# A two-MoE transformer kernel: the attention's input norm in groups of two, two and three times four batches, with its statistics one tile every second step, and inverse roots on GpSimd

## What was changed

- The norm ahead of attention is made in five groups (`NEXT`): tiles 0 to 3, 4 to 7, then three groups of eight. The first needs only two combined batches; batches 2 and 3 are combined by VectorE in the attention's start, where group 1 is normalised too. Batch 2's transpose moves into body 0.
- VectorE's statistics of groups 2 to 4 are made one tile every second step in bodies 0, 4 and 8, each pair after its batch is combined; in bodies 1, 5 and 9 only the merge is left.
- For all groups but the first `next_` and the last `post_` one, GpSimd computes (variance + eps)^-0.5 with a power operation, in place of ScalarE's square root and VectorE's reciprocal.
- GpSimd's gathers are issued in another order: at most one batch ahead of the combines within a group of four, and eight in a row at a group's beginning.
- The routing of the first part of the second expert stage is spread over steps of bodies 11 and 12, and its rank matmul is two steps later. Of the first group's scatters, those of two tiles stay ahead of the rows of group 2 (four before) and those of the last four tiles go behind its low part.
- Tokens are laid out with consecutive rows in one partition, so loads and stores of x, and loads of expert results at the end, have longer contiguous pieces.

```diff
--- before.py
+++ after.py
...
+    NEXT = ((0, 4), (4, 4), (8, 8), (16, 8), (24, 8))
...
-        xd = x.rearrange("b (c p) d -> p (b c) d", p=P)
-        od = out.rearrange("b (c p) d -> p (b c) d", p=P)
+        xd = x.rearrange("b (p c) d -> p b (c d)", p=P)
+        od = out.rearrange("b (p c) d -> p b (c d)", p=P)
+        xrows = xres[:, :, :].rearrange("p (b c) d -> p b (c d)", c=CB)
...
-                 11: {0: ("P", 4), 6: ("P", 5), 8: ("P", 6), 11: ("P", 7), 13: ("gate", 7)}, 12: {6: ("rank", 0)},
+                 11: {0: ("P", 4), 6: ("P", 5), 8: ("P", 6), 11: ("P", 7), 13: ("gate", 7)}, 12: {8: ("rank", 0)},
...
-                kinds = names(b, output, ahead, project, output and project)
-                group = (b + GB - 1) // GB if b % GB == 1 and b < LAST - 2 else None
-                split = (b - 1) // GB + 1 + ((b - 1) % GB > 0) if b > 0 else None
+                kinds = names(b, output, ahead, project, project)
+                group = b // GB + 2 if b % GB == 1 and b < LAST - 2 else None
+                split = sum(t <= CB * (b + 2) for t, _ in NEXT)
...
-                ys = ytok_dram.rearrange("(k t p) d -> k p t d", k=TOPK, p=P)
+                ys = ytok_dram.rearrange("(k p t) d -> k p t d", k=TOPK, p=P)
...
-            pool.iota(idt_i[:, :], pattern=[[P, T]], base=0, channel_multiplier=1)
+            pool.iota(idt_i[:, :], pattern=[[1, T]], base=0, channel_multiplier=T)
...
+            def root(t, n):
+                link(pool.tensor_scalar(varx[:, 0:n], var[:, ds(t, n)], 1.0 / (D * XS * XS), 1e-5 / (XS * XS),
+                                        ALU.mult, ALU.add))
+                return pool.tensor_tensor(rstd[:, ds(t, n)], varx[:, 0:n], nhalf[:, 0:n], ALU.pow)
+
+            def next_root(g):
+                pool.wait_ge(Next.var, g + 1)
+                root(*NEXT[g]).then_inc(Next.rstd, 1)
+
             def next_rows(g):
+                first, n = NEXT[g]
                 pool.wait_ge(Next.lo, g)
+                next_root(g)
                 pool.wait_ge(Next.rstd, g + 1)
-                for j in range(GT):
-                    t = GT * g + j
+                for j in range(n):
+                    t = first + j
                     last = pool.tensor_scalar(xnb[:, j, :], xres[:, t, :], mean[:, t:t + 1], rstd[:, t:t + 1],
                                               ALU.subtract, ALU.mult)
                 last.then_inc(Next.norm, 1)
                 pool.wait_ge(Next.hi, g + 1)
-                h = group(hl, g)
+                h = next_group(hl, g)
                 pool.tensor_tensor(h[:, :, D:2 * D], xnb, h[:, :, 0:D], ALU.subtract).then_inc(Next.lo, 1)
 
             def post_rows(g):
-                pool.wait_ge(Post.rstd, g + 1)
+                pool.wait_ge(Post.var, g + 1)
+                link(root(GT * g, GT))
...
             moe_rows()
             for f in range(4):
+                if f == 2:
+                    pool.wait_ge(moe[0].ygath[1], 64)
                 fetch_y(f)
             pool.memset(negmax, 0.0).then_inc(Att.zeroed, 1)
-            for f in range(4, 8):
-                pool.wait_ge(moe[0].last, 2 * (f - 3))
-                fetch_y(f)
+            pool.wait_ge(moe[0].last, 2)
+            fetch_y(4)
+            next_root(1)
             pool.wait_ge(moe[0].y, 2 + NBLK + NS)
-            for g in range(1, NG):
-                for f in range(GB * g, GB * (g + 1)):
+            for g in range(2, len(NEXT)):
+                first = NEXT[g][0] // CB
+                for f in range(first, first + GB):
+                    if f == first and g > 2:
+                        pool.wait_ge(Next.combined, f - 7)
+                        fetch_y(f)
+                    if f + 1 < first + GB:
+                        if f < 7:
+                            pool.wait_ge(moe[0].last, 2 * (f - 2))
+                        else:
+                            pool.wait_ge(Next.combined, f - 6)
+                        fetch_y(f + 1)
                     combine(f)
-                    if g + 1 < NG:
-                        pool.wait_ge(Next.combined, f - 3)
-                        fetch_y(f + 4)
                 next_rows(g)
-                if g == NG - 2:
+                if g == 3:
                     post_rows(0)
                     post_lo(0)
             post_rows(1)
             post_lo(1)
             sum_first()
             place_first()
-            post_send(0, GT // 2)
+            post_send(0, GT // 4)
             post_rows(2)
+            post_send(GT // 4, GT // 2)
+            post_lo(2)
             post_send(GT // 2, GT)
-            post_lo(2)
...
             def next_turns():
-                for b in range(3):
-                    pe.wait_ge(Next.lo, 1)
-                    if b >= 2:
-                        pe.wait_ge(Next.xT, b - 1)
+                pe.wait_ge(Next.lo, 1)
+                for b in range(2):
                     for c in range(CB):
                         for h in range(2):
                             o = c * 2 * P + h * P
-                            last = pe.transpose(TB[b % 2][:, o:o + P],
+                            last = pe.transpose(TB[b][:, o:o + P],
...
-                    if s == 3 and body.group is not None:
-                        next_std(body.group)
-                    if s == 3 and body.var is not None:
-                        post_std(body.var)
...
                 values(body1, 0)
                 qk_hi(body1)
+                next_hi(1)
                 for name in STACKS:
                     stack(body1, name, 1)
...
-                    for f in range(GB):
+                    for f in range(2):
                         if f == 0:
                             dve.wait_ge(m.y, 2 + NBLK + SA)
                         combine_gathered(f)
-                        if SA + 2 + f < NS:
-                            result_shared(SA + 2 + f)
+                        result_shared(SA + 2 + f)
...
             def next_stats(g):
-                t = GT * g
-                for j in range(GT):
+                t, n = NEXT[g]
+                dve.wait_ge(moe[0].last, t + n)
+                for j in range(n):
                     last = dve.bn_stats(stats[:, ds(t + j, 1), :], xres[:, ds(t + j, 1), :])
                 last.then_inc(Next.stats, 1)
 
+            def next_tile(g, j):
+                first, n = NEXT[g]
+                if j % CB == 0:
+                    dve.wait_ge(Next.combined, (first + j) // CB - 3)
+                done = dve.bn_stats(stats[:, ds(first + j, 1), :], xres[:, ds(first + j, 1), :])
+                if j == n - 1:
+                    done.then_inc(Next.stats, 1)
...
+            def next_rows(g):
+                first, n = NEXT[g]
+                dve.wait_ge(Next.rstd, g + 1)
+                for j in range(n):
+                    t = first + j
+                    last = dve.tensor_scalar(xnb[:, j, :], xres[:, t, :], mean[:, t:t + 1], rstd[:, t:t + 1],
+                                             ALU.subtract, ALU.mult)
+                last.then_inc(Next.norm, 1)
+
+            def next_lo(g):
+                dve.wait_ge(Next.hi, g + 1)
+                h = next_group(hl, g)
+                dve.tensor_tensor(h[:, :, D:2 * D], xnb[:, 0:NEXT[g][1], :], h[:, :, 0:D], ALU.subtract)\
+                    .then_inc(Next.lo, 1)
+
             def next_first():
-                dve.wait_ge(moe[0].last, CB * GB)
                 next_stats(0)
                 next_var(0)
                 next_rstd(0)
-                dve.wait_ge(Next.rstd, 1)
-                for t in range(GT):
-                    last = dve.tensor_scalar(xnb[:, t, :], xres[:, t, :], mean[:, t:t + 1], rstd[:, t:t + 1],
-                                             ALU.subtract, ALU.mult)
-                last.then_inc(Next.norm, 1)
-                dve.wait_ge(Next.hi, 1)
-                h = group(hl, 0)
-                dve.tensor_tensor(h[:, :, D:2 * D], xnb, h[:, :, 0:D], ALU.subtract).then_inc(Next.lo, 1)
+                next_rows(0)
+                next_lo(0)
...
-                    if body.group is not None:
-                        if s == 0:
-                            dve.wait_ge(Next.combined, GB * body.group)
-                            next_stats(body.group)
-                        if s == 1:
-                            next_var(body.group)
-                        if s == 5:
-                            next_rstd(body.group)
-                    if body.var is not None and s == 2:
+                    if b in (0, 4, 8) and s % 2 == 0:
+                        next_tile(b // GB + 2, s // 2)
+                    if body.group is not None and s == 0:
+                        next_var(body.group)
+                    if body.var is not None and s == 4:
                         post_var(body.var)
-                    if body.var is not None and s == 5:
-                        post_rstd(body.var)
...
+                    if (b, s) == (11, 14):
```

(125 more changed lines are left out.)

47 lines of the change are left out of this document (20 added, 27 removed).

## The computation

```python
x = x + attn_a(layernorm(x))   # Q,K L2-normalised; Q * mean over rows of (K * V)
x = x + ffn(layernorm(x))      # shared MLP + 8 experts of 512, top 2 of a softmax router
x = x + attn_b(layernorm(x))   # 16 heads of 8: softmax(q k^T / sqrt(8)) v, then out_w, out_b
x = x + ffn(layernorm(x))      # the same router, experts and shared MLP again
# ffn(x) = x + sh_mlp(x) + sum over the two chosen experts e of weight_e * expert_e(x)
```

## Baseline

| | before |
|---|---|
| median of 3 runs | 842.72 us (842.4 to 845.43) |
| profiled execution: own time, span | 845.18 us, 843.4 us |
| busy PE / PEld / DVE / ACT / POOL | 677.3 / 482.1 / 631.8 / 535.4 / 483.2 us |
| mean granted TensorE clock | 0.902 of full speed |
| chain that ended last | PE 54%, DVE 24%, ACT 9%, issue 6%, POOL 4%, DMA 2% |

### One profiled run, no edit

How to read it: one execution, slowest core, us unless ns; L and a number is a source line. 1 busy time by engine, 2 the same in 40 slices (tenths; PEclk the granted TensorE clock), 3 DMA queues, 4 the chain that set the end, 5 groups by cost and what they waited for, 6 DMA issues and landing times.

```text
span 843.4 us, 22798 instructions
## 1 busy us (share of the span) xinstructions
PE 677.3 (80%) x7807; PEld 482.1 (57%) x7808; DVE 631.8 (75%) x1403; ACT 535.4 (63%) x1268; POOL 483.2 (57%) x497
## 2 busy tenths in 40 slices
PE   0565599699999807989988989988987989999980
PEld 0333489589889703334433444443436978988980
DVE  6599888487777345889989898888854448778848
ACT  3665854366666413688878788878865446666640
POOL 3997606678774477758237206108765527777740
PEclk9999599799999955699979899999898999999995
DMA  7232300133235111101000000000111313333246
GB/s 197 64 86 31 100 2 2 43 96 87 79 89 69 51 50 39 39 1 39 15 2 2 2 2 1 2 2 28 48 49 40 94 48 88 86 82 87 74 108 200
DMA packets 62745, 46.88 MB, mean 56 GB/s; under 512 B 8771, under 2 KB 57067, under 8 KB 62680
## 3 DMA queue, kind: packets, MB, share of 16 engines
q1 hardware_dynamic: 53592, 28.02, 12.4%
q0 software_dynamic: 9088, 17.98, 8.4%
HBM read 26.76 MB, written 20.13 MB: 56 GB/s over the span
## 4 chain that ended last, share of the span: by engine, by line
PE 54%; DVE 24%; ACT 9%; issue 6%; POOL 4%; DMA 2%; SPq 1%; DVEq 0%; ACTq 0%; POOLq 0%
PE ps L897 26%; PE ps L1041 12%; DVE mx L2273 8%; PE ps L1294 5%; PE ps L1056 4%; DVE xres L2170 2%; PE ps L1133 2%; POOL gy L772 2%; POOL rows L845 2%; ACT xn L1427 1%; PE ps L1307 1%; ACT scratch L1634 1%; DVE stats L1739 1%; DVE hlo L2266 1%; DVE hhi L2260 1%
## 5 line engine op out<-in xcount | busy, mean ns | idle before, releaser
L1514 ACT ACTIVATE h<-ps,b1T 128x256 f32<-128x256 f32 x440 | 171.8, 479 | 58.0 <-PE ps L897 58.0
L2273 DVE TENSOR_REDUCE mx<-ps 128x2 f32<-128x512 f32 x256 | 171.4, 685 | 25.9 <-PE ps L897 24.2
L1634 ACT ACTIVATE scratch<-ps 128x512 f32<-128x512 f32 x256 | 151.9, 614 | 39.5 <-PE ps L897 37.5
L897 PE MATMUL ps<-xg,w1s 128*128 128x256 f16 x936 | 118.9, 279 | 10.8 <-issue 9.5
L897 PE MATMUL ps<-kst,qst 32*128 32x256 f16 x512 | 103.7, 298 | 17.7 <-DVE mx L2273 16.2
L1041 PE MATMUL ps<-w2s,hhi 128*128 x1248 | 117.3, 219 | 0.0
L856 POOL DMA_INDIRECT ytok<-yst,didx x78 | 89.3, 1145 | 43.9 <-DVE yst L2104 22.9
L758 POOL DMA_INDIRECT scratch<-rows,tok_i x78 | 90.2, 1157 | 26.8 <-issue 23.2
L897 PEld LDWEIGHTS ps<-xg,w1s 128*128 x936 | 89.1, 100 | 25.5 <-issue 14.5
L897 PE MATMUL ps<-hlo,kst 32*128 32x256 f16 x512 | 97.0, 291 | 4.8 <-ACT scratch L1634 4.6
L1540 ACT ACTIVATE xg<-ps 128x512 f16<-128x512 f16 x78 | 46.6, 597 | 83.5 <-PE ps L1133 82.7
(11 more groups left out here) (317 smaller groups left out, 1392.9 us busy)
## 6 DMA issues: line engine op xcount, KB each, us to landing
gy<-rows SPq DMA_DIRECT2D x39, 136.0 KB, 2.2
ysorted<-yst SPq DMA_DIRECT2D x39, 128.0 KB
h<-in_L_ffn_ew SPq DMA_DIRECT2D x16, 256.0 KB, 3.0
scratch<-ytok SPq DMA_DIRECT2D x16, 256.0 KB, 3.4
xres<-in_L_attn_a_x SPq DMA_DIRECT2D x4, 512.0 KB, 6.1
rows<-hl SPq DMA_DIRECT2D x4, 512.0 KB, 3.1
out_x<-xres SPq DMA_DIRECT2D x4, 512.0 KB, 4.3
scratch<-rows,tok_i POOLq DMA_INDIRECT x78
```

The lines of the kernel that those rows point to most:

```text
L897: return pe.matmul(o, a, b, start=start, stop=stop)
L1514: last = act.activation(h32[:, u % 2, f], HB[u % 2][:, f], ACT.Gelu_apprx_tanh, bias=b1T[:, ds(e * CH + c, 1)], scale=1.0 / PS)
L1634: act.activation(prb[:, (s // 4 * 4 + (s + 2) % 4) % 8, :], ps[:, s % 2, :], ACT.Exp, scale=HD ** -0.5 / (PS * PS))\
L2273: dve.tensor_reduce(mx[:, c, j:j + 5:4], ps[:, 2 + s % 2, :].rearrange("p (n k) -> p n k", n=2), AX_X, ALU.max).then_inc(Att.mx, 1)
```

## A guess before measuring

The prediction took the entry as a serial chain and the bodies as bound by VectorE and ScalarE together. Its terms were 11 + 10 - 3 + 2 = 20 us, so 842.7 - 20 = 823 us, range 813 to 833.

## Timing with the edit

Run time went down by 4.0%.

| | before | changed |
|---|---|---|
| median (10 runs each, measured together) | 845.38 us | 812.19 us |
| ratio, 95% interval | | 0.9604 (0.9578 to 0.963) |
| profiled execution: own time, span | 845.18, 843.4 us | 810.15, 808.4 us |
| busy PE / DVE / ACT / POOL | 677.3 / 631.8 / 535.4 / 483.2 us | 657.6 / 626.5 / 522.9 / 496.7 us |
| mean granted TensorE clock | 0.902 | 0.934 |

The busy times of VectorE and ScalarE hardly fell (by 5.3 and 12.5 us) and TensorE's by 19.7, while the span fell by 35.0. The page of the changed kernel, its span in 40 slices, shows where the clock is still low: a digit under 9 is a slice with over a fifth of its time at half speed.

What follows compares the result with a forecast made beforehand.

Steps and rivals of the forecast that it cites:

- The entry: Start of attention, a serial chain: statistics after two combined batches, transposes near 302 us, maxima near 314; 11 us off.
- The term for the bodies: Attention bodies: table loads and statistics bursts leave; 4 us off body 5, 2 off each of bodies 1, 9 and 13.
- The give-back of 3 us: Bodies 0, 4 and 8, made busier by statistics on VectorE, and batch 2's transpose: 3 us given back.
- Longer DMA pieces and split routing: Loads and stores in longer pieces, and the split routing: together 2 us off.
- The scatters do not eat this: GpSimd's scatters would not consume the bodies' gain, as GpSimd was idle 11.71 us before the last group.
- The way to the slower side: Bodies 0, 4, 8: GpSimd's gathers late for statistics, VectorE stalls, TensorE's clock falls; 850 us, chance of slower 0.03.

## Afterwards

### Why the prediction was right in its direction and wrong in its size

The forecast was 823 us (813 to 833), 20 us off; the kernel took 812.19, 33 us off, just outside the range.

**Main cause.** Two parts carry most of it, and both are waits that went away. The first is the entry: the attention starts about 13 us earlier, since its first norm waits for two combined batches instead of four. The first maximum stands at 313.62 us, 326.64 before, and at 312.5 with roots and statistics both put back. This was read from the timelines and not run alone, and the gathers' new order acts in the same stretch. From the first combine to the first exponential the five traces with the small first group took 36.5 to 40.1 us, the three without it 50.1 to 50.9.

The second is that the square roots have left ScalarE's stream inside the attention. Each had held the exponentials for about 3 us (two table loads of 1.28 us and one or two roots); TensorE ran short of work and then went on at 1.2 GHz, the lower of its two clock levels. Body 13 of the kernel before shows it, with ScalarE between its loads and TensorE in steps of 2 us:

```profile
581.32 1.28 ACT L1479 ACT_TABLE_LOAD   x1
582.61 0.30 ACT L1479 ACTIVATE rstd<-var,epsx 128x8 f32<-128x8 f32 x1
582.93 1.28 ACT L1634 ACT_TABLE_LOAD   x1
584.23 0.60 ACT L1634 ACTIVATE scratch<-ps 128x512 f32<-128x512 f32 x1
```

```profile
core 0: us, PE busy (x) PEld busy (x) DVE busy (x) ACT busy (x) POOL busy (x), PEclk, DMA share, GB/s
582.00:584.00 2.00, 1.18 (x17) 0.54 (x9) 1.15 (x3) 1.97 (x3) 1.70 (x2) 1.00 0.21 70
584.00:586.00 2.00, 1.12 (x8) 0.62 (x8) 0.34 (x1) 1.99 (x6) 2.00 (x4) 1.00 0.00 0
586.00:588.00 2.00, 1.66 (x14) 0.43 (x13) 1.80 (x5) 1.45 (x5) 2.00 (x4) 0.61 0.00 0
588.00:590.00 2.00, 2.00 (x24) 0.66 (x20) 1.60 (x7) 1.12 (x3) 1.83 (x3) 0.50 0.03 8
590.00:592.00 2.00, 2.00 (x18) 0.87 (x16) 1.02 (x2) 1.35 (x4) 1.69 (x2) 0.50 0.10 35
```

TensorE is busy 1.18 and 1.12 of 2 us while ScalarE is away and just after; then its clock falls to 0.50, and now VectorE and ScalarE have idle time. This body took 21.6 to 22.1 us in the three traces with the root on ScalarE and 15.6 to 16.1 in the five without. In the time of the whole kernel, the roots alone put back into the changed kernel gave 837.69 us, 25.5 more. Put back where the statistics too come eight tiles at once, as before the change, they cost only 9.7 (823.82 against 814.09). From the other side, the roots moved to GpSimd in the kernel before, with the new order of scatters, gave 830.85 us where the kernel before took 844.51. So the roots have no single price: it lay between 10 and 26 us.

**The entry was right.** The prediction had the transposes at 302 us and the maxima at 314; they came at 301.38 and 313.62. It took 11 us off; by the first exponential it was 13.7, and between 10.1 and 14.4 over all pairs of traces with and without the small first group.

**The term for the bodies was mis-sized, the step that failed.** A body is one of the 16 stages of the attention's pipeline. The prediction took 4 us off body 5 and 2 off each of bodies 1, 9 and 13, 10 in all, and gave 3 back, 7 net; measured were 22.3 us net. Body 5 lost 5.2, body 9 3.8, body 13 5.9, and bodies 0 and 1 together 4.8: 19.7 us. With the roots alone put back into the changed kernel the same bodies grew by 4.7, 5.5, 5.5 and 5.5. The prediction named the clock of 0.77 in body 5 and then priced bodies 1, 9 and 13 at 2 us each, less than the 2.6 us of the two table loads. So the stall was counted there and the clock behind it was not: over body 13 the granted clock rose from 0.77 to 1.00. Its premise, that VectorE and ScalarE together bind a body, left out TensorE, which was busy 14.62 of 15.5 us in body 2, more than ScalarE with 13.73, which leaves little room for a lower clock.

**The give-back of 3 us, for the bodies that the spread statistics and a transpose make busier, was wrong in sign over all of them.** Bodies 2 to 4 did get longer, by 4.0 us, but the other bodies without a root got shorter by more, so that all of them together gained 2.7. With the statistics alone put back in bursts of eight tiles the kernel took 814.09 us, not told apart from 812.19, so spreading them is no main cause.

**Longer DMA pieces and split routing, 2 us.** For the longer pieces no gain can be told: the statistics of the input ended 0.9 us earlier, but by the first combine 0.4 us was left of it, and the part behind the attention took 206.0 to 210.3 us in the five traces with the new layout and 208.5 to 209.1 in the three without. Body 12, where part of the routing is spread, took 17.8 us in all five traces with the split routing, 19.5 in the kernel before. So the routing may have given the 2 us; it was not run alone.

**"The scatters do not eat this" was right for the changed kernel and wrong as an argument.** A scatter is one of GpSimd's indirect DMAs of the second expert stage's rows, and each takes about 1.26 us of its queue. The prediction looked at the 11.71 us of idle time of GpSimd before the last scatters. The scatters that could eat the gain stood earlier, 16 of them ahead of the low part of a norm that TensorE reads in body 14; the change leaves eight. With the roots alone moved, all of the gain was lost there (850.39 us, ratio 1.005): TensorE waited 5.0 us for the low part and went on at the lower clock. With the new order added it took 830.85 us, and with only the old order put back into the changed kernel 823.41. So the order of scatters guards about 12 us of the changed kernel. In the kernel before it can be worth little, since no wait for the low part stood in body 14 (17.2 us there as in the changed kernel); that was not run.

**The way to the slower side did not happen as told.** It had GpSimd deliver too late for the statistics in bodies 0, 4 and 8; none of the 24 waited. But the mechanism, GpSimd late and the clock falling behind it, is just what the two runs with the old order showed, at another place.

**The clock's share.** Over the attention with its entry the time at 1.2 GHz fell from 98.8 to 37.6 us, while the stretch became 36.1 us shorter, 0.59 us for each. Among the changed kernel and the three that put roots, bursts or both back, the stretch was 308.1, 314.4, 326.9 and 336.0 us with 37.6, 49.6, 76.2 and 99.1 us at 1.2 GHz: 27.9 us longer for 61.5 us more, 0.45 us for each. The Trainium skill, "TensorE: Matmul & The Clock Gate", section "HAM oscillation — how this bites in real kernels", reckons the penalty as half of the throttled time. The 0.45 lies near it, but other pairs of traces give 0.29 (the roots alone moved, against the kernel before) and 0.72 (the old order of scatters, against the changed kernel), so nothing here tests it. These are relations between traces; no run changed the clock by itself, and stalls are part of both numbers.

**What stays open.** With the roots on ScalarE, statistics spread over the bodies gave 837.69 us and bursts of eight tiles 823.82. The time at the lower clock differs by 23 us between their traces; what sets that off wasn't tried. Nor were the small first group, the layout, the split routing and the order of the gathers run by themselves. With roots and statistics both in their old places 22 us of the gain stayed, 14.4 of it in the entry; the other 8 are not assigned.

### What to carry to other kernels

In a pipeline that runs near its limit, price a stall by the stretch it lengthens and not by the instruction: a pair of table loads of 2.6 us cost about 5 us a body when put back into the changed kernel, and 5.5 to 6.3 in body 13 in every comparison, where TensorE's clock fell behind it. With the statistics in bursts it was 1.2 to 3.7 us in the other bodies, so the price belongs to the kernel around it. When a change makes the critical engines faster, look at every queue that feeds them for the piece that has the least slack next, in its order and not in its idle sum; a saving can come to nothing (850 us) until a few lines elsewhere move. And parts of a change are not terms of a sum: undo each alone and both together before giving either a price.

### What the runs showed of the hardware

- A switch of ScalarE's tables cost its 1.28 us load and no more: with the roots put back on ScalarE, the load began at 422.55 us, 0.02 behind the activation before it, and the square root began 0.02 us behind the load. The Trainium skill, "ScalarE: Activation LUTs", section "What ACT_TABLE_LOAD costs", adds a drain of about 1.38 us, 2.66 in all; the trace doesn't show it here, and the measurement decides.
- The power operation on GpSimd took 1.05 us for 4 elements a partition and 1.67 us for 8, in place of a square root on ScalarE and a reciprocal on VectorE.
- After one stall of 5.0 us TensorE stayed at 1.2 GHz for the rest of body 14 and the whole of body 15, 16.94 us with 16.26 us of busy matmuls (the roots alone moved). It need not: after a stall of 6.39 us (the old order put back) the clock was full again for body 15 (1.00), and in the other kernels body 15 ran at 0.86 to 1.00.
- The same instructions can meet either clock from trace to trace. In the entry TensorE's clock was 0.96 from 309 to 313 us in the changed kernel and 0.50 in the changed kernel with its statistics back in bursts of eight tiles, an edit that acts only after the entry; the entry took 37.2 and 40.1 us.
